# Compact rotation tables through DRAM and a second buffer of rounded keys, in the key stage of a cross-attention and expert kernel

## What was changed

Frequencies repeat every 32 rows. Instead of the angles of all 2048 tokens on each of 128 partitions, partitions 32i to 32i+31 now hold those of tokens 512i to 512i+511, so VectorE and ScalarE work on 128 x 512. ScalarE then writes the four pieces of each table to DRAM as rows of 2048 tokens, waits until they have landed, and reads the 32 rows four times into the full tables; the transfers are issued in its own queue. The rounded keys get a second pair of buffers, used by turns by the blocks, each with a semaphore of its own for its stores. In the query stage two tiles change places in memory, and VectorE waits for the stores of both buffers before its loop.

```diff
-        k_hi, k_lo = sb("k_hi", [P, 2, BLK], F32R), sb("k_lo", [P, 2, BLK], F32R)
+        k_hi = [sb(f"k_hi{i}", [P, 2, BLK], F32R) for i in range(2)]
+        k_lo = [sb(f"k_lo{i}", [P, 2, BLK], F32R) for i in range(2)]
...
-        angle = sb("angle", [P, NT])
-        turns = sb("turns", [P, NT])
+        PARTS = P // HD
+        PART = NT // PARTS
+        angle = sb("angle", [P, PART])
+        turns = sb("turns", [P, PART])
...
-                        sp.dma_start(pos, io["pos"].partition_broadcast(P)).then_inc(pos_in, 16)
+                        for i in range(PARTS):
+                            sp.dma_start(pos[i * HD:(i + 1) * HD, :], io["pos"][bass.ts(i, PART)]
+                                         .partition_broadcast(HD)).then_inc(pos_in, 16)
...
-                with sp.Fori(2, NBLK) as blk:
-                    load_block(blk)
-                    store_keys(blk - 2)
-                with sp.Fori(NBLK - 2, NBLK) as blk:
-                    store_keys(blk)
+                with sp.Fori(1, NBLK // 2) as pair:
+                    for half in range(2):
+                        load_block(pair * 2 + half)
+                        store_keys(pair * 2 + half - 2, half)
+                for half in range(2):
+                    store_keys(NBLK - 2 + half, half)
...
+                def pass_tables():
+
+                    act.wait_ge(tables_done, 2)
+                    for table, small in enumerate((angle, turns)):
+                        for i in range(PARTS):
+                            act.dma_start(keep["table_scr"][table, :, bass.ts(i, PART)],
+                                          small[i * HD:(i + 1) * HD, :]).then_inc(tables_out, 16)
+                    act.wait_ge(tables_out, 16 * 2 * PARTS)
+                    for table, full in enumerate((sin, cos)):
+                        for r in range(P // HD):
+                            act.dma_start(full[r * HD:(r + 1) * HD, :], keep["table_scr"][table]).then_inc(tables_in, 16)
...
-                act.wait_ge(angles_done, 1)
-                act.activation(sin[:], angle[:], ACT.Sin, scale=sign[:, 0:1]).then_inc(tables_done, 1)
                 act.wait_ge(angles_done, 2)
-                act.activation(cos[:], turns[:], ACT.Sin).then_inc(tables_done, 1)
+                act.activation(angle[:], angle[:], ACT.Sin, scale=sign[:, 0:1]).then_inc(tables_done, 1)
+                act.activation(turns[:], turns[:], ACT.Sin).then_inc(tables_done, 1)
+                pass_tables()
...
-                dve.wait_ge(tables_done, 2)
+                dve.wait_ge(tables_in, 16 * 2 * (P // HD))
...
-                                dve.wait_ge(k_out, (blk + 1) * 32)
+                                dve.wait_ge(k_out[half], (pair + 1) * 32)
...
-                            dve.tensor_copy(k_hi[:, c, :], k_rot[:]).then_inc(split_done, 1)
+                            dve.tensor_copy(k_hi[half][:, c, :], k_rot[:]).then_inc(split_done, 1)
```

More of the change, by code:

```diff
@@ L111, in kv_stage @@
         v_ready, v_free, k_ready, k_free = sem("v_ready"), sem("v_free"), sem("k_ready"), sem("k_free")
+        tables_out = sem("tables_out")
+        tables_in = sem("tables_in")
         rope_step, split_done, k_out = sem("rope_step"), sem("split_done"), keep["k_out"]
@@ L132, in load, with load_block @@
                     sp.dma_start(raw[:, i, :, :], source[:, column].rearrange("(c p) t -> p c t", p=P)).then_inc(raw_in[i], 16)
-                def load_block(blk):
+                def load_block(blk, first=False):
                     for j in range(PAIRS):
-                        if isinstance(blk, int):
+                        if first:
                             sp.wait_ge((w_lo_done, c_lo_done)[j % 2], PAIRS // 2 + j // 2 + 1)
@@ L150, in _, with store_keys @@
                     if j == PAIRS // 2 - 1:
-                        sp.dma_start(pos, io["pos"].partition_broadcast(P)).then_inc(pos_in, 16)
+                        for i in range(PARTS):
+                            sp.dma_start(pos[i * HD:(i + 1) * HD, :], io["pos"][bass.ts(i, PART)]
+                                         .partition_broadcast(HD)).then_inc(pos_in, 16)
                         sp.dma_start(freq[:], io["freq"]).then_inc(small_in, 16)
                         sp.dma_start(sign[:], io["sign"]).then_inc(small_in, 16)
-                def store_keys(blk):
+                def store_keys(blk, half):
                     sp.wait_ge(split_done, blk * 4 + 4)
-                    for h, part in enumerate((k_hi, k_lo)):
+                    for h, part in enumerate((k_hi[half], k_lo[half])):
                         sp.dma_start(keep["k_scr"][h, :, bass.ts(blk, BLK)].rearrange("(c p) t -> p c t", p=P),
-                                     part[:].bitcast(F32)).then_inc(k_out, 16)
-                load_block(1)
+                                     part[:].bitcast(F32)).then_inc(k_out[half], 16)
+                load_block(1, True)
                 for t in range(TPB):
@@ L283, in _ @@
                 dve.sem_inc(k_free, 4)
-                dve.sem_inc(k_out, 32)
+                for i in range(2):
+                    dve.sem_inc(k_out[i], 32)
                 for j in range(PAIRS):
@@ L288, in _ @@
                                       w_hi[:, 2 * j:2 * j + 2, :].bitcast(F32), ALU.subtract).then_inc(w_lo_done, 1)
-                dve.wait_ge(pos_in, 16)
+                dve.wait_ge(pos_in, 16 * PARTS)
                 dve.wait_ge(small_in, 32)
@@ L332, in _ @@
                             dve.wait_ge(rope_step, n * 4 + 4)
-                            dve.tensor_copy(k_hi[:, c, :], k_rot[:]).then_inc(split_done, 1)
+                            dve.tensor_copy(k_hi[half][:, c, :], k_rot[:]).then_inc(split_done, 1)
                             dve.wait_ge(split_done, n * 2 + 1)
-                            dve.tensor_tensor(k_lo[:, c, :], k_rot[:], k_hi[:, c, :].bitcast(F32),
+                            dve.tensor_tensor(k_lo[half][:, c, :], k_rot[:], k_hi[half][:, c, :].bitcast(F32),
                                               ALU.subtract).then_inc(split_done, 1)
@@ L399, in query_stage @@
         q_hi, q_lo = sb("q_hi", [P, 2, BLK], F32R), sb("q_lo", [P, 2, BLK], F32R)
+        other, left = sb("other", [P, 2, BLK]), sb("left", [P, 2, BLK])
         w_hi, w_lo = sb("w_hi", [P, KC, D], F32R), sb("w_lo", [P, KC, D], F32R)
@@ L402, in query_stage @@
         x_lo = sb("x_lo", [P, 2, KC, BLK], F32R)
-        other, left = sb("other", [P, 2, BLK]), sb("left", [P, 2, BLK])
         ident = keep["ident"]
@@ L443, in _ @@
                     store_q(NBLK - 2, c)
-                sp.wait_ge(keep["k_out"], 32 * (NBLK + 1))
+                for stored in keep["k_out"]:
+                    sp.wait_ge(stored, 32 * (NBLK // 2 + 1))
                 sp.wait_ge(t_ready, NBLK * TPB)
@@ L477, in _ @@
                     act.copy(w_hi[:, k, :], raw[:, k % WQ_RING, :]).then_inc(w_hi_done, 1)
-                act.wait_ge(keep["k_out"], 32 * (NBLK + 1))
+                for stored in keep["k_out"]:
+                    act.wait_ge(stored, 32 * (NBLK // 2 + 1))
                 with act.Fori(0, NBLK - 1) as blk:
@@ L592, in _ @@
                 split_w(dve, 7)
+                for stored in keep["k_out"]:
+                    dve.wait_ge(stored, 32 * (NBLK // 2 + 1))
                 with dve.Fori(0, NBLK - 1) as blk:
@@ L1626, in program @@
         scratch("q_scr", [2, D, NT])
+        scratch("table_scr", [2, HD, NT])
         scratch("xn", [NT, D])
@@ L1654, in program @@
         keep["q_in"] = [ctx.enter_context(nc.semaphore(f"q_in{i}")) for i in range(NKV // 2)]
-        keep["k_out"] = ctx.enter_context(nc.semaphore("k_out"))
+        keep["k_out"] = [ctx.enter_context(nc.semaphore(f"k_out{i}")) for i in range(2)]
         keep["q_out"] = [ctx.enter_context(nc.semaphore(f"q_out{i}")) for i in range(2)]
```

## The computation

```python
def _rope_cos_sin(position_ids):
    inv_freq = 1.0 / 10000.0 ** (jnp.arange(0, 32, 2) / 32)
    freqs = position_ids[..., None].astype(jnp.float32) * inv_freq
    emb = jnp.concatenate((freqs, freqs), axis=-1)
    return jnp.cos(emb)[:, None], jnp.sin(emb)[:, None]

q, k, v = heads(layernorm(x) @ Wq), heads(ctx @ Wk), heads(ctx @ Wv)
q = q * cos + rotate_half(q) * sin
k = k * cos + rotate_half(k) * sin
probs = softmax(q @ repeat(k, 4).T / sqrt(32))
x = x + merge(probs @ repeat(v, 4)) @ Wo
# then x + experts(layernorm(x)), top 2 of 16, each silu(x g) * (x u) through d
```

## Where the time went without the edit

| what | value |
|---|---|
| median of 3 runs | 1228.25 us (1225.96 to 1229.23) |
| profiled execution, time | 1226.32 us |
| profiled execution, span | 1224.6 us |
| TensorE matmul busy | 1072.2 us, 88% of the span |
| VectorE busy | 707.8 us, 58% |
| ScalarE busy | 530.1 us, 43% |
| GpSimd busy | 567.1 us, 46% |
| TensorE busy from 45 to 60 us, granted clock | 13.16 us, 1.00 |
| TensorE busy from 60 to 75 us, granted clock | 6.71 us, 0.66 |
| TensorE busy from 75 to 90 us, granted clock | 15.00 us, 1.00 |
| TensorE busy from 120 to 135 us, granted clock | 6.58 us, 0.66 |

### Its profile

How to read it: one execution, slowest core, us unless ns; L and a number is a source line. 1 busy time by engine, 2 the same in 40 slices (tenths; PEclk the granted TensorE clock), 3 DMA queues, 4 the chain that set the end, 5 groups by cost and what they waited for, 6 DMA issues and landing times. The chain is left out here.

```text
span 1224.6 us, 21687 instructions
## 1 busy us (share of the span) xinstructions
PE 1072.2 (88%) x7513; PEld 886.4 (72%) x7513; DVE 707.8 (58%) x1397; ACT 530.1 (43%) x1481; POOL 567.1 (46%) x774
## 2 busy tenths in 40 slices
PE   6877799999767999999999999969459998999995
PEld 5866678888655888888888888758347776677773
DVE  5976677673366688888888888745831111111111
ACT  4310321121166777777777777605223322223221
POOL 5521344444467666666666666500233443344442
PEclk9989899999978999999999999999659999999998
DMA  7431543626675847566574742089956777777776
GB/s 267 162 104 69 189 122 114 176 87 135 174 173 134 188 111 190 146 149 170 125 181 114 190 121 88 32 330 394 300 167 135 158 159 168 164 159 166 167 170 104
DMA packets 91470, 197.45 MB, mean 161 GB/s; under 512 B 8368, under 2 KB 50352, under 8 KB 89776
## 3 DMA queue, kind: packets, MB, share of 16 engines
q1 hardware_dynamic: 77840, 146.89, 42.0%
q0 software_dynamic: 13536, 49.29, 19.1%
HBM read 132.71 MB, written 63.44 MB: 160 GB/s over the span
## 5 line engine op out<-in xcount | busy, mean ns | idle before, releaser
L900 POOL TENSOR_SCALAR a_prob<-a_prob,a_inverse 128x256 f32<-128x256 f32 x512 | 241.6, 493 | 163.9 <-DVE a_inverse L912 163.9
L858 ACT ACTIVATE a_prob<-a_s,a_neg_max 128x256 f32<-128x256 f32 x512 | 236.1, 474 | 72.7 <-DVE a_neg_max L984 71.8
L806 PE MATMUL a_t<-ident,a_prob 128*128 128x128 f32 x1024 | 139.5, 281 | 24.1 <-POOL a_prob L900 23.6
L984 DVE TENSOR_REDUCE a_neg_max<-a_s 128x4 f32<-128x1024 f32 x128 | 152.9, 1195 | 7.8 <-PE a_s L795 7.7
L1514 PE MATMUL e_g<-gu,e_x_t 128*128 x752 | 152.2, 356 | 2.2 <-ACT e_x_t L1559 2.2
L1484 POOL DMA_INDIRECT out<-e_y,kept_token x47 | 74.6, 1587 | 169.3 <-DVE e_y L1590 130.7
L1514 PEld LDWEIGHTS e_g<-gu,e_x_t 128*128 128x128 f32 x752 | 140.4, 192 | 16.5 <-issue 16.1
L806 PEld LDWEIGHTS a_t<-ident,a_prob 128*128 128x128 f32 x1024 | 117.1, 144 | 31.4 <-POOL a_prob L900 30.0
L836 PE MATMUL a_o<-a_w_hi,a_c_hi 128*128 128x512 f32 x256 | 112.0, 438 | 4.9 <-DVE a_x L932 4.2
L529 PE MATMUL q_q<-rounded,q_w_hi 128*128 128x512 f32 (+1 forms) x256 | 102.3, 399 | 2.5 <-DVE q_x_lo L565 2.5
L858 ACT ACTIVATION_READ_ACCUMULATOR a_prob<-a_s,a_neg_max 128x1 f32 x512 | 104.3, 204 | 0.0
(11 more groups left out here) (202 smaller groups left out, 1940.1 us busy)
## 6 DMA issues: line engine op xcount, KB each, us to landing
rounded<-q_scr SPq DMA_DIRECT2D x128, 256.0 KB, 5.4
gu<-gu SPq DMA_DIRECT2D x8, 1792.0 KB, 17.1
kv_raw<-ctx_t SPq DMA_DIRECT2D x16, 512.0 KB, 7.2
space<-x SPq DMA_DIRECT2D x16, 512.0 KB, 5.3
q_scr<-q_q_hi SPq DMA_DIRECT2D x32, 256.0 KB, 2.6
q_scr<-q_q_lo SPq DMA_DIRECT2D x32, 256.0 KB, 3.3
rounded<-k_scr SPq DMA_DIRECT2D x32, 256.0 KB, 8.4
a_x<-x SPq DMA_DIRECT2D x8, 1024.0 KB, 7.0
```

The costliest lines, as they stand in the source:

```text
L806: mm = pe.transpose(ps_t[:, c, r * P:(r + 1) * P], prob[:, n % RING, r, c * P:(c + 1) * P], ident[:])
L858: e = act.activation(prob[:, n % RING, r, :], ps_s[n % 2][:, r, :], ACT.Exp, bias=neg_max[:, n % RING, r:r + 1], accum_out=total[:, n % RI ...
L900: e = pool.tensor_scalar(prob[:, n % RING, r, :], prob[:, n % RING, r, :], inverse[:, n % RING, r:r + 1], 1.0, ALU.mult, ALU.mult)
L984: dve.tensor_reduce(neg_max[:, n % RING, :], ps_s[n % 2][:], AX.X, ALU.max, negate=True).then_inc(max_done, 1)
```

## Timing with the edit

Change in run time: -1.4%.

The changed kernel took 1211.15 us as the median of four runs (1205.99 to 1215.95), beside 1227.96 us for the kernel before (1225.96 to 1229.23): a ratio of 0.9862, 95% interval 0.9828 to 0.9895. The four runs were 1205.99, 1207.45, 1214.85 and 1215.95 us, and the profiled one is the slowest of them (span 1214.2 us, against 1224.6 us).

The account below looks back on a forecast made before the run. The prediction took TensorE to set the key stage's pace, apart from two standstills; removing them gives 10.1 + 7.4 = 17.5 us, all on the path, with about 1 us perhaps returning: 1211 us, 1203 to 1221 holding 8 times in 10.

Parts of the forecast that it names:

- two waits that the change removes: Key stage: TensorE's 10.1 us at block 2, and the 8.4 us before the query stage's first copy, from VectorE's store waits.
- the angle passes: Key stage, angle arithmetic: passes a quarter as long, three from 11.1 to about 3 us, all ten from about 27 to 8.
- the detour through DRAM: Tables out to DRAM and back: 15 us from ScalarE's sines at about 35 us, at most 20; landing near 50 to 55.
- one reason: Block 2: about 1 us may come back as a stall, because ScalarE's wait on the tables delays its rounding.
- the later stages: After the key stage: every later stage begins behind it, so the whole gain of 17.5 us is on the path.
- TensorE's wait at block 2: Key stage: tables land before TensorE wants the key sums at 58 us, so its 10.1 us of waiting go.
- The hand-over at the end of the stage: Key stage's end: with two buffers it ends with TensorE's values, gaining 8.4 us less about 1 us, 7.4 us.
- the sum: Key stage's total gain: 10.1 us at block 2 plus 7.4 us at the stage's end, 17.5 us.

## Looking back

### Why the prediction came out as it did

The time, 1211 us, was forecast within the noise. The mechanism, two waits that the change removes, was right. Two sizes inside it were off (the angle passes and the detour through DRAM), one reason was wrong, and the later stages did not follow unchanged.

**The main cause.** The key stage ends when the later of two chains ends: TensorE's, with ScalarE's last copy of values, or VectorE's rotation of keys. The change shortens both. The compact tables let VectorE begin to rotate at 58.37 us instead of 66.85 us, so that TensorE's wait of 10.1 us became 1.0 us; the second pair of buffers took away VectorE's 15.6 us of waiting for stores. Together they show in the start of the query stage, 18.4 us earlier (124.51 to 106.09 us). The table gives the ends in us; each is the start of the last instruction plus its duration.

| kernel | TensorE's chain ends | VectorE's chain ends | query stage starts | median time |
|---|---|---|---|---|
| before | 116.15 | 122.96 | 124.51 | 1225.41 |
| compact tables alone | 108.31 | 116.76 | 118.31 | 1219.55 |
| two key buffers alone | 115.68 | 109.04 | 115.95 | 1217.74 |
| whole change, tables' DRAM scratch moved | 106.41 | 100.66 | 106.70 | 1208.77 |
| whole change | 105.81 | 100.54 | 106.09 | 1211.15 |

In each row the query stage starts 0.3 us after ScalarE's last copy or 1.6 us after VectorE's last key, whichever is later. Each half alone leaves the other chain as the end: the tables alone gain 6.2 us, the buffers alone 8.6 us, together 14.8 us, and the two at once 18.4 us. (The times of the whole change come from another set of runs, beside 1227.96 us for the kernel before.)

**TensorE's wait at block 2.** In its third block of 512 tokens, block 2, TensorE may not overwrite the key sums of block 0 before VectorE has begun to rotate them, and that waits for the tables. The prediction said that the 10.1 us which TensorE lost there would go, with perhaps 1 us back. It went to 1.0 us. The reason given for that 1 us was wrong: ScalarE's wait for the tables did not delay its rounding, which began block 2 at 50.27 us, against 50.91 us before. What was late were the tables themselves, so that VectorE released the key sums late. With the tables' DRAM scratch moved behind the normalized rows, and all else as in the changed kernel, they had landed by 58.05 us, blocks 0 and 1 ended at 59.66 us, and TensorE did not wait there for VectorE.

**The hand-over at the end of the stage.** The prediction had 7.4 us to gain here. From the start of the last value copy to the query stage's first copy it was 8.95 us before (124.51 - 115.56) and is 0.86 us now (106.09 - 105.23): 8.1 us gained.

**The terms that were mis-sized.** The prediction cut the arithmetic of angles to a quarter, three passes from 11.1 to about 3 us and all ten to about 8 us. The three passes took 6.31 us, and all ten ran from 21.21 to 37.48 us, 16.3 us. Most of them ran beside GpSimd's subtractions, and there an instruction of a quarter of the elements was not four times as quick (2.52 us against 3.31 us). ScalarE's sines so began at 37.57 us, where the prediction had about 35. The larger miss is the detour of the tables through DRAM, out of the small tiles and back into the full ones: estimated at 15 us from the sines on, and at most 20, it took 20.8 us (37.57 to 58.37 us), 8.0 us until the loads were issued at 45.58 us and 12.8 us until the last had landed. So the tables landed at 58.4 us, not at 50 to 55 us. That cost only the 1.0 us at block 2, since TensorE wanted the key sums at 58.9 us: the detour had no margin left, and 8.5 us of VectorE's waiting for it overlapped work of TensorE.

**What the sum left out.** TensorE needed 47.26 us for blocks 2 and 3 before (from 58.20 + 10.1 to 115.56 us) and 45.33 us now (from 58.90 + 1.0 to 105.23 us). In the stretch from 60 to 75 us its granted clock had been 0.66. Behind the long wait it was 0.50, the 1.2 GHz level, from 68 to 72 us, and the first ten key products followed one another at 0.44 us each (68.29 to 72.72 us), the later ones at 0.23 us: ten times 0.21 us is 2.1 us. In the changed kernel the stretch from 60 to 75 us has 1.00, the 2.4 GHz level. The stretch in the kernel before, then in the changed one (stretch, length, busy us and count of TensorE, its weight loads, VectorE, ScalarE and GpSimd, granted clock, DMA share, GB/s):

```profile
60.00:75.00 15.00, 6.71 (x20) 5.38 (x21) 13.83 (x32) 0.00 (x0) 1.44 (x1) 0.66 0.00 1
...
60.00:75.00 15.00, 15.00 (x82) 12.87 (x83) 13.54 (x23) 0.08 (x1) 0.86 (x1) 1.00 0.43 128
```

On the other side, blocks 0 and 1 ended 0.7 us later (58.90 against 58.20 us). So the key stage gave 18.4 us (9.1 at block 2, 8.1 at the hand-over, 1.9 from the clock, less 0.7) where the sum had 17.5. The median gain of 16.8 us (1227.96 - 1211.15) is a little less, and the profiled run shows the later stages taking some back: the query, attention and router stages took 1.5 us more (777.1 against 775.7 us from the first copy to the first gather), and the expert stage 6.6 us more. The prediction let the later stages follow unchanged behind this one, and that step holds only within these few us. Two of the expert stage's 47 steps account for 5.2 of the 6.6 us (9.88 against 7.02 us, and 9.74 against 7.38 us), each with TensorE at a lower granted clock (0.83 and 0.86 over the step, against 1.00). TensorE was busy 1.7 and 1.2 us longer in them (7.77 against 6.03 us, 7.10 against 5.88 us); the other 2.3 us are longer waiting. But the second of them was as long with the compact tables alone and with the tables' DRAM scratch moved (9.83 and 9.71 us), and there the whole expert stage took 322.5 and 323.4 us, no more than the 324.4 us of before. So the cause of the 6.6 us stays open, and so does that of the spread of the runs between 1206 and 1216 us. That the median met 1211 us so closely is in part luck: no single run lay nearer to it than 3.5 us.

### What to carry to other kernels

When a stage ends with a hand-over to all engines, write down when each engine's chain ends, and size a change by the later of them: here either half of the change alone gave 6.2 or 8.6 us, and both together 18.4 us. A buffer that is written, stored and written again needs a second copy as soon as its store takes longer than the slack of the engine that fills it. And when elementwise work is cut in size, look first at what runs beside it, for a duration taken from a disturbed stretch need not shrink with the elements (here 3.31 to 2.52 us for a quarter of them).

### What the runs showed of the hardware

Many of VectorE's instructions between SBUF tiles took longer while GpSimd ran. In the kernel with the compact tables and the one pair of key buffers of before, GpSimd starts five subtractions of 128x1024 at 21.73 us, 2.7 us each, and VectorE's passes over 128 x 512 go from 0.43 to 2.52 us at that moment (VectorE's and GpSimd's timelines of that kernel):

```profile
21.69 0.43 DVE L320 TENSOR_SCALAR kv_turns<-kv_angle 128x512 f32<-128x512 f32 x1
22.15 2.52 DVE L321 TENSOR_SCALAR kv_turns<-kv_turns 128x512 f32<-128x512 f32 x1
...
21.73 13.60 POOL L229 TENSOR_TENSOR kv_c_lo<-kv_raw,rounded 128x1024 fp32r<-128x1024 f32 x5 [2.02 <-ACT rounded L211]
```

Even an instruction on 128 x 4 can pay it: the first of the inverse square root took 2.43 us in the kernel before, beside GpSimd, and 0.17 us in the changed kernel, where it ran at 43.83 us with GpSimd idle. Not all do: in the kernel before, two statistics of `x` took 1.24 us beside GpSimd (at 52.78 us), as they did without it, and in the changed kernel the product that reads the key sums from PSUM took its usual 0.69 us there (at 77.24 us). By the Trainium skill, page "SBUF — State Buffer", section "Who interferes with whom", VectorE in its two-port modes, or with two inputs in SBUF beside a GpSimd instruction that reads SBUF, contends with GpSimd for a shared pair of SBUF ports, which is locked for a whole instruction. These durations agree, since a VectorE pass of 0.43 us took about as long as one GpSimd subtraction.

The loads to 32 partitions each moved less than loads of 128 partitions had. Eight of 256 KB, issued from 45.58 us on, had landed by 58.37 us: 2.10 MB in 12.8 us is about 164 GB/s, where the stretch from 36 to 45 us moved 330 GB/s, most of it loads of 128 partitions. By the Trainium skill, page "SBUF — State Buffer", section "Door 1: The DMA port swizzle", partitions 0 to 31 reach only 8 of the 16 ports. The slower rate could come from that, but the four loads of a table cover all 128 partitions between them and overlap in time, and no run here separates the ports from the cost of one transfer, so the cause is not shown.
